# A stack of eight layers: the ternary layer two tiles deep, and another entry into both expert layers

**Trace summary.** One profiled execution on the slowest core, in us unless ns is written; L12 is line 12 of the kernel. 1 busy time (PEld: TensorE's weight loads), 2 busy tenths in 40 slices (PEclk: granted clock), 3 DMA queues, 4 the chain that ended last, 5 costly groups with the idle time before them and its releaser, 6 DMA issues.

```text
span 1474.8 us, 16162 instructions
## 1 busy us (share of the span) xinstructions
PE 1266.2 (86%) x5469; PEld 907.5 (62%) x5469; DVE 1019.6 (69%) x1223; ACT 760.1 (52%) x1652; POOL 545.9 (37%) x314
## 2 busy tenths in 40 slices
PE   8897578999999997869758999999997799998565
PEld 4454266767676664358427777777765688886232
DVE  3769689888989883139749999999953433334544
ACT  3452467777767673433255666666633333332542
POOL 1205435454535330147315433344303455553000
PEclk9999779999999999879889999999996899998886
DMA  2000221212112101033021212222102443440000
GB/s 95 4 4 0 93 68 50 68 50 68 60 59 73 46 11 42 4 88 100 18 107 62 87 64 74 86 86 86 37 0 80 123 114 112 112 115 27 0 11 18
DMA packets 36325, 88.75 MB, mean 60 GB/s; under 512 B 6448, under 2 KB 12224, under 8 KB 35875
## 3 DMA queue, kind: packets, MB, share of 16 engines
q1 hardware_dynamic: 36259, 87.90, 19.2%
HBM read 86.38 MB, written 1.50 MB: 60 GB/s over the span
## 4 chain that ended last, share of the span: by engine, by line
PE 72%; DVE 13%; ACT 7%; issue 4%; DMA 2%; POOL 2%; SPq 0%; DVEq 0%; ACTq 0%; POOLq 0%
PE bank L1645 12%; PE bank L1662 7%; PE bank L846 6%; PE bank L1192 5%; PE bank L826 4%; PE bank L1259 4%; PE bank L856 4%; PE bank L786 4%; PE bank L1205 3%; PE bank L133 2%; PE bank L458 2%; PE bank L818 2%; PE bank L836 2%; PE bank L1247 2%; PE bank L1219 2%
## 5 line engine op out<-in xcount | busy, mean ns | idle before, releaser
L582 POOL TENSOR_TENSOR arena<-arena 128x1024 f32<-128x1024 f32 x64 | 181.7, 2841 | 259.3 <-DVE arena L589 246.8
L589 DVE TENSOR_TENSOR_SCAN arena<-arena 128x1024 f32<-128x1024 f32 x64 | 160.1, 2501 | 3.6 <-POOL arena L582 2.4
L1838 POOL TENSOR_TENSOR arena<-arena 128x512 f32<-128x512 f32 x68 | 95.6, 1411 | 88.9 <-DVE arena L1788 50.3
L596 DVE TENSOR_TENSOR arena<-arena 128x1024 f32<-128x1024 f32 x64 | 123.1, 1924 | 0.1
L1645 PE MATMUL bank<-h_high,w_high 128*128 128x512 f32 x272 | 109.0, 401 | 12.5 <-POOL w_low L1813 12.5
L1773 DVE TENSOR_TENSOR hidden_low<-arena,hidden_high 128x512 fp32r<-128x512 f32 x68 | 55.1, 846 | 89.8 <-ACT hidden_high L1708 89.5
L900 ACT ACTIVATE arena<-bank,arena 128x256 f32<-128x256 f32 x128 | 70.4, 566 | 76.3 <-DVE arena L983 76.3
L1645 PE MATMUL bank<-h_low,w_high 128*128 128x512 f32 x272 | 108.3, 398 | 0.0
L1645 PE MATMUL bank<-h_high,w_low 128*128 128x512 f32 x272 | 107.9, 397 | 0.0
L1788 DVE TENSOR_TENSOR arena<-arena,bank 128x512 f32<-128x512 f32 x68 | 46.1, 686 | 82.5 <-PE bank L1645 80.5
L846 PE MATMUL bank<-arena 128*128 128x256 f32 x256 | 85.5, 508 | 3.4 <-DVE arena L999 2.7
(11 more groups left out here) (286 smaller groups left out, 3456.0 us busy)
## 6 DMA issues: line engine op xcount, KB each, us to landing
arena<-s_bc_dram SPq DMA_DIRECT2D x32, 1024.0 KB, 5.5
arena<-in_l2e_w_dram SPq DMA_DIRECT2D x25, 256.0 KB, 3.5
arena<-in_l_w_dram SPq DMA_DIRECT2D x16, 384.0 KB, 3.1
arena<-l2e_share_dram SPq DMA_DIRECT2D x22, 256.0 KB, 3.9
arena<-l1e_share_dram SPq DMA_DIRECT2D x18, 256.0 KB, 4.1
arena<-in_l_qk_dram SPq DMA_DIRECT2D x16, 256.0 KB, 5.8
arena<-in_l2e_w_dram SPq DMA_DIRECT2D x25, 128.0 KB, 3.2
arena<-in_l1e_w_dram SPq DMA_DIRECT2D x9, 256.0 KB, 3.8
```

The lines of the kernel that those rows point to most:

```text
L582: pool.tensor_tensor(self.fed[e][:, :], self.du[:, e, :], self.bc[n % 2][:, 0, :], ALU.mult).then_inc(self.fed_ready, 1)
L589: dve.tensor_tensor_scan(self.state[e][:, :], self.decay[e][:, :, :].rearrange("p b l -> p (b l)"), self.fed[e][:, :], 0.0, ALU.mult, ALU. ...
L596: eng.tensor_tensor(self.state[e][:, :], self.state[e][:, :], self.bc[n % 2][:, 1, :], ALU.mult).then_inc(self.weighed_ready, 1)
L1838: pool.tensor_tensor(self.hidden[:, t, :], self.gated[:, t, :], self.row_share[s][:, half(t)], ALU.mult).then_inc(self.hidden_ready, 1)
```

**Starting point.**

| what | before |
|---|---|
| median of 3 runs | 1465.73 us |
| the profiled execution's own time | 1476.62 us |
| its span | 1474.8 us, mean granted clock 0.916 |
| TensorE busy | 1266.2 us (86%), 5469 matmuls |
| VectorE busy | 1019.6 us (69%) |
| ScalarE busy | 760.1 us (52%) |
| GpSimd busy | 545.9 us (37%) |
| the chain that ended last | TensorE 72%, VectorE 13%, ScalarE 7%, issue 4%, DMA 2%, GpSimd 2% |

**Computes.**

```python
x = x + L1_ffn(layernorm(x))    # 16 experts of 64 rows, top 4, and a shared one of 64 with a sigmoid gate
...
h = rmsnorm(x)                  # second half of L2_ffn: 16 experts of 176 rows, top 6
probs = softmax(h @ gate_w.T); cw = top6(probs), normalized
routed = sum_e cw[:, e] * (silu(h @ eg[e].T) * (h @ eu[e].T)) @ ed[e].T
shared = (silu(h @ sg.T) * (h @ su.T)) @ sd.T         # 352 rows, weight 1 for every token
out = x + routed + shared
...
# L3_ffn, on x = layernorm(x): weights are scale * {-1, 0, 1}
scale = max(mean(abs(w)), 1e-5); q = clamp(round(w / scale), -1, 1)
h = relu(x @ w1)**2                                    # 1024 wide
xmax = max(max(h, -1), 1e-5)
h = round(h / xmax * 255) / 255 * xmax
out = h @ w2
```

**Patch.** The expert layers make the two parts of `h` with ScalarE and VectorE (`HighLow`, which other layers had already), and ScalarE splits the first weight chunk between the norm's squares and its scale. In the large expert layer the shared expert's 352 rows come first (`lead=352`): the first two chunks are multiplied by ones, and the shares are turned and stored after the second chunk's products instead of after the first's. The second ternary weight is made after the last chunk's VectorE work instead of before it. The ternary layer uses `HighLow` and fp32r products (two for each piece instead of three in bf16), has two of every buffer and bank, turns `x` around the norm's products, and is unrolled. The `y` buffer gets a place of its own.

```diff
 class Norm:
-    def scalar(self, act):
+    def scalar(self, act, between=None):
...
                            ACT.Square).then_inc(self.squares_ready, 1)
+        if between is not None:
+            between(act)
         for t in range(NH):
             act.wait_ge(self.var_ready, t + 1 + self.past["var_ready"])
 class Experts:
     def schedule(self, eng, up, down, shares=None):
         up(0, 0, 0)
-        if shares is not None:
+        if shares is not None and not self.lead:
             shares(eng)
         up(1, 1, 0)
+        if shares is not None and self.lead:
+            shares(eng)
         down(0, 0, 0)
...
     def sync(self, sp):
+        if self.lead:
+            sp.wait_ge(self.low_ready, 1 + self.past["low_ready"])
+            self.load_weights(sp, 2, 0)
         sp.wait_ge(self.share_t_ready, 2 + self.past["share_t_ready"])
         sp.dma_start(self.share_dram[:, :], self.share_t[:, :]).then_inc(self.share_stored, 16)
         sp.wait_ge(self.share_stored, 16 + self.past["share_stored"])
-        for s in range(2):
-            self.load_shares(sp, s, s)
+        if not self.lead:
+            for s in range(2):
+                self.load_shares(sp, s, s)
         def step(n, s):
-            sp.wait_ge(self.low_ready, n + 1 + self.past["low_ready"])
-            self.load_weights(sp, n + 2, s)
+            if n or not self.lead:
+                sp.wait_ge(self.low_ready, n + 1 + self.past["low_ready"])
+                self.load_weights(sp, n + 2, s)
...
     def tensor(self, pe, beside=None, beside_read=None):
-        pe.wait_ge(self.h_low_ready, NH + self.past["h_low_ready"])
+        self.parts.wait(pe)
...
+    def scalar_first(self, act):
+        self.scalar_split(act, 0, 0, 0)
     def vector(...):
         self.schedule(dve, up, down)
+        if beside_end is not None:
+            beside_end(dve)
         dve.wait_ge(self.down_done, self.chunks + self.past["down_done"])
...
     def gpsimd(self, pool):
-        self.ready(pool)
-        for t in range(NH):
-            pool.tensor_copy(c.h_high[:, :, half(t)], c.h[:, :, half(t)]).then_inc(self.h_high_ready, 1)
-            pool.wait_ge(self.h_high_ready, t + 1 + self.past["h_high_ready"])
-            pool.tensor_tensor(c.h_low[:, :, half(t)], c.h[:, :, half(t)], c.h_high[:, :, half(t)].bitcast(F32),
-                               ALU.subtract).then_inc(self.h_low_ready, 1)
...
         split(0, 0)
+        if self.lead:
+            self.free(pool)
+            for s in range(2):
+                pool.memset(self.row_share[s][:, :], 1.0).then_inc(self.ones_ready, 1)
...
-            pool.wait_ge([self.share0_loaded, self.share1_loaded][s],
-                         use * 32 + 32 + self.past[("share0_loaded", "share1_loaded")[s]])
+            if self.lead and isinstance(n, int) and n < 2:
+                pool.wait_ge(self.ones_ready, n + 1)
+            else:
+                pool.wait_ge([self.share0_loaded, self.share1_loaded][s],
+                             use * 32 + 32 * (not self.lead) + self.past[("share0_loaded", "share1_loaded")[s]])
 class NormedExperts:
-        self.norm.scalar(act)
+        self.norm.scalar(act, self.experts.scalar_first)
+        self.parts.scalar(act)
         for g in range(4):
             self.scan.scalar_in(act, g)
 class CausalLayer:
-        self.experts.vector(dve, self.vector_beside)
+        self.experts.vector(dve, self.vector_beside, lambda dve: self.following.vector_weights(dve, 1))
     def vector_beside(self, dve, n):
         if n == 0:
             self.following.vector_weights(dve, 0)
-        if n == self.experts.chunks - 2:
-            self.following.vector_weights(dve, 1)
 class TernaryFFN:
+    def schedule(self, up, middle, down):
+        T = self.TILES
+        for j in range(T + 1):
+            if j < 2:
+                up(j)
+            if j >= 1:
+                middle(j - 1)
+                if j + 1 < T:
+                    up(j + 1)
+                down(j - 1)
...
+        def up(j):     # TensorE
+            if j >= 2:
+                pe.wait_ge(self.relu_ready, 2 * j - 2)
             for n in range(2):
                 for k in range(DC):
-                    for part in range(3):
...
+                    for b, src in enumerate((c.h_high, c.h_low)):
+                        mm = pe.matmul(c.bank[2 * (j % 2) + n][:, :], src[:, k, j * P:(j + 1) * P],
+                                       self.fc[:, k, half(n)], start=k + b == 0, stop=k + b == 2)
                 mm.then_inc(self.up_ready, 1)
...
+        self.norm.tensor_mean(pe)
+        turn_x(0)
+        turn_x(1)
+        self.norm.tensor_var(pe)
+        turn_x(2)
+        turn_x(3)
+        self.norm.wait(pe)
+        self.parts.wait(pe)
+        pe.wait_ge(self.tern_ready, 2)
+        self.schedule(up, turn, down)
...
+        self.norm.scalar(act)
+        copy_x(0)
+        copy_x(1)
+        self.parts.scalar(act)
+        copy_x(2)
+        copy_x(3)
+        self.schedule(up, middle, lambda j: None)
...
+        def up(j):     # VectorE
+            s = j % 2
+            dve.wait_ge(self.relu_ready, 2 * j + 2)
+            dve.tensor_reduce(self.top[s][:, :], self.relu[s][:, :], AX.X, ALU.max).then_inc(self.top_ready, 1)
...
+            dve.tensor_scalar(self.xmax[s][:, :], self.top[s][:, :], self.top[s][:, :], self.floor[:, :], ALU.mult,
+                              ALU.max).then_inc(self.xmax_ready, 1)
+            dve.wait_ge(self.xmax_ready, j + 1)
+            dve.reciprocal(self.inv_xmax[s][:, :], self.xmax[s][:, :]).then_inc(self.inv_ready, 1)
...
+            dve.tensor_scalar(self.shifted[s][:, :], self.sq[s][:, :], self.inv_xmax[s][:, :], self.ROUND, ALU.mult,
+                              ALU.add).then_inc(self.shifted_ready, 1)
...
+            dve.tensor_scalar(self.steps[s][:, :], self.shifted[s][:, :], -self.ROUND, None,
+                              ALU.add).then_inc(self.steps_ready, 1)
...
     def gpsimd(self, pool):
-        pass
+        for j in range(self.TILES):
...
+            pool.tensor_scalar(self.from_steps[s][:, :], self.xmax[s][:, :], self.unit[:, :], None,
+                               ALU.mult).then_inc(self.from_ready, 1)
```

More of the change, by code:

```diff
@@ L1492, with __init__ @@
     EXPERTS = 16
-    def __init__(self, core, name, top_k, chunks, expert_rows, sigmoid_gate, free, ready, x_added):
-        self.free = free
+    def __init__(self, core, name, top_k, chunks, expert_rows, sigmoid_gate, free, ready, parts, x_added, lead=0):
+        self.free, self.parts, self.lead = free, parts, lead
         self.c, self.top_k, self.chunks, self.expert_rows, self.sigmoid_gate = core, top_k, chunks, expert_rows, sigmoid_gate
@@ L1566, in load_shares, with column @@
     def load_shares(self, sp, n, s):
-        first = n * P // self.expert_rows
-        split = min((first + 1) * self.expert_rows - n * P, P)
-        cut = split if split < P else P // 2
+        def column(at):
+            return self.EXPERTS if at < self.lead else min((at - self.lead) // self.expert_rows, self.cols - 1)
+        cut = next((at for at in range(1, P) if column(n * P + at) != column(n * P)), P // 2)
         for at, end in ((0, cut), (cut, P)):
-            row = min((n * P + at) // self.expert_rows, self.cols - 1)
+            row = column(n * P + at)
             sp.dma_start(self.row_share[s][at:end, :], self.share_dram[row:row + 1, :].broadcast_to(
@@ L1685, in scalar_shares, with scalar_split @@
                            ACT.Copy).then_inc(self.share_t_ready, 1)
+    def scalar_split(self, act, n, s, use):
+        act.wait_ge(*loads((self.w0_loaded, self.w1_loaded), self.past, ("w0_loaded", "w1_loaded"), s, use))
+        if not (isinstance(n, int) and n < 2):
+            act.wait_ge(self.up_ready, n * 4 - 4 + self.past["up_ready"])
+        act.activation(self.high[s], self.w[s][:, :], ACT.Copy).then_inc(self.high_ready, 1)
+    def scalar_first(self, act):
+        self.scalar_split(act, 0, 0, 0)
     def scalar(self, act, beside=None):
         c = self.c
[L1690 to L1695, removed]
         def down_high(n, s, use):
@@ L1721, in up @@
             if not (isinstance(n, int) and n == self.chunks - 1):
-                split(n + 1, 1 - s, use + s)
+                self.scalar_split(act, n + 1, 1 - s, use + s)
             for t in range(NH):
@@ L1734, in scalar, with vector @@
         self.schedule(act, up, down, shares)
-    def vector(self, dve, beside=None):
+    def vector(self, dve, beside=None, beside_end=None):
         c, E, T = self.c, self.EXPERTS, TOK // P
@@ L1851, in __init__ @@
         self.norm = Norm(core, "l1f", c.x, c.h, c.eps5[:, 0:1], ready)
-        self.experts = Experts(core, "l1e", 4, 9, 64, True, ready, self.norm.wait, x_added)
+        self.parts = HighLow(core, self.norm)
+        self.experts = Experts(core, "l1e", 4, 9, 64, True, ready, self.norm.wait, self.parts, x_added)
     def sync(self, sp):
@@ L1968, in gpsimd @@
```

(185 more changed lines are left out.)

58 lines of the change are left out of this document (32 added, 26 removed).

**Estimate beforehand.** Three stretches were taken as bound by chains of waits, not engine throughput: ternary layer 35 us, large expert layer 15, small expert layer 6, together 56 us off 1465.73, about 1410 us, between 1397 and 1424.

**Effect.** The kernel now needs 4.0% less time.

The changed kernel takes 1411.81 us (median of 4, 1406.83 to 1415.77) against 1471.56 us (median of 4, 1462.96 to 1477.86): a ratio of 0.9599, 95% interval 0.9549 to 0.9649, or 59 us less with 52 to 66 in the interval. Beside the experiments the kernel before was run seven more times (median 1468.67 us), and once beside the last of them (1465.85 us); one of the seven, 1892.12 us at a granted clock of 0.631, is a slow run that no ratio uses.

What follows compares the result with a forecast made beforehand.

Steps and rivals of the forecast that it cites:

- the tiles' term: Ternary layer's eight tiles: VectorE sets the pace at 4.3 us, plus about 11 us passing through; 41 us instead of 70.8.
- Ahead of the tiles: Ternary layer before its tiles: 3.77 us of transposes leave the chain and the two-stage split becomes one, about 5 us.
- the 35 forecast for this layer: Whole ternary layer: faster tiles and the shorter stretch ahead of them together save 35 us.
- Fewer products: Ternary layer's tiles: 8 up-products instead of 12, counted together with two of each buffer, without a size of its own.
- its strongest counter-case: Ternary tiles: TensorE stays at the low clock, tiles still take 8.9 us; with ScalarE's waits, 1476 us; no separate chance.
- The large expert layer: Large expert layer: earlier first products, down products without the shares' wait, and a later second ternary weight; 15 us saved.
- GpSimd's steps on `h`: Large expert layer's entry: ScalarE and VectorE split in halves, releasing the first products near 1121 instead of 1127.68 us.
- The late second ternary weight: End of the large expert layer: moving the second ternary weight behind the last chunk gives 2 us.
- The waits feared in return: Large expert layer: part of the gain returns as waits for absolute sums and chunk 3's late weights; no separate size.
- The small expert layer: Small expert layer: weight split leaves the chain and up-products start beside the scan's last activations; 6 us saved.
- The other counter-case: Both expert layers: ScalarE waits for first weights before either norm's scale, 5 us each; with low clock, 1476 us.

Runs made afterwards that it cites:

- a run in which the scan's products had the same length: The changed kernel with a third product for each piece in the ternary layer's first multiplication, twelve a tile instead of eight: 1416.31 us.

**Why the prediction was right.**

The kernel got 59 us faster, 4.0% (ratio 0.9599, 0.9549 to 0.9649), and 1410 us had been forecast against 1411.81 measured. The main cause is the order of the ternary layer's tiles, for which two of every buffer make room: VectorE now rounds the next tiles while TensorE and ScalarE finish an earlier one, instead of waiting for it. With VectorE's order alone put back, the buffers, the eight products and everything else kept, the kernel took 1446.94 us, 35 us of the 59, and its tiles 72.5 us against 34.9 with the change and 70.4 before it.

**What bounds the tiles.** The prediction held that a tile passes through all engines before the next, and that VectorE would set the pace. Both are shown. Before, VectorE was busy 32.1 us of 73.0 and waited 30.5 us for its own tile's down products. After, it waits once in the tiles, 2.1 us before the last result, and takes 3.54 us a tile. TensorE is close behind with 3.24 us a tile, and the first half of the chain of waits in the tiles lies on it. The Trainium skill, Perfetto Trace Analysis, section Optimization Strategy, says that the same gap repeating on the engine that should be saturated can mean that there is not enough SBUF or PSUM to allocate the next tile. The trace before agrees in the gap (3.8 us in each of 8 tiles), but here two of every buffer do not close it: with them in place and VectorE's program in the old order it waited 39.3 us in the eight tiles.

**The size of the tiles' term.** 41 us had been forecast for all tiles, 4.3 us a tile and 11 us for the first to pass through; 35.3 were measured. The pace was mis-sized: 3.54 us a tile, which leaves 10.5 us for the passing through. The 4.3 came from VectorE's busy time before, 4.0 us a tile and a margin, but the change also took three of its nine steps in each tile from it, all small ones: VectorE's busy time over the tiles fell to 27.5 us, 3.4 a tile. Ahead of the tiles 5 us had been forecast, and 5.4 were measured (21.5 us from the layer's first transposes to its first tile before, 16.1 from the norm's means after). The forecast took the transposes to leave the chain of waits altogether; about 2 us of them are still in it. Adding the new ternary layer alone to the kernel before took 35 us off (interval 28 to 43), which is the 35 forecast for this layer; in the traces it is more, as said below.

**Fewer products.** They were counted with the depth. By themselves they are worth little: with twelve products again the kernel took 1416.31 us, 4.5 us more, its tiles 40.5 us instead of 34.9, and TensorE then sets the pace at 4.15 us a tile.

**The clock.** The prediction did not count on it, and its strongest counter-case was that TensorE would stay at the low clock. The granted clock over the tiles, a mean of stretches at 1.2 and at 2.4 GHz, rose from 0.76 to 0.91. It fell to 0.70 with the old order of VectorE, in which eight equal products took up to 3.52 us instead of 1.90; before it fell, TensorE had waited for VectorE in each tile, 1.4 us in the first and 3.7 us in the second. The Trainium skill, TensorE: Matmul & The Clock Gate, section Part 1: The HAM clock gate, says that the low clock (1.2 GHz) is the default and activity releases the engine to 2.4 GHz; the runs agree with that direction. So the order pays twice: by an estimate from the rounds of that run, 3.7 us a tile are the order and 1.5 the clock.

**The large expert layer.** 15 us had been forecast. From its norm's products to its first addition to `x` it takes 230.2 us instead of 247.9, 17.7 less. The forecast took 6.7 us of GpSimd's steps on `h` out of its entry; the first product comes only 5.5 us earlier in the changed kernel's trace and 3.3 us in four other runs with the same entry, because the routing products on TensorE, 4.72 us at a granted clock of 0.77 in the first and 7.01 us at 0.50 in the others, now stand there instead. With the shared expert last again the kernel took 1421.20 us, 9.4 us more: the two chunks that need no shares hide the 4.5 us store and the 4.3 us load. The late second ternary weight, for which 2 us had been forecast, saves 1.9 us of the last wait (3.9 to 2.0). The waits feared in return hardly exist: 2.4 us for the absolute sums, as before, and 0.4 us for a late weight.

**The small expert layer.** 6 us had been forecast for taking the first weight split out of the chain of waits. With the split late again, in one execution, and against a run in which the scan's products had the same length, the layer ends about 7 us later. Both expert layers together, by the times of the kernel with the new ternary layer alone (1433.22 us), bring 21.4 us; 15 and 6 had been forecast.

**The other counter-case.** The prediction feared that ScalarE would wait 5 us in each expert layer for the first weights before it forms the norm's scale. ScalarE does split them there, but it waited only 1.0 us for them in the small layer and 1.2 us in the large one, and in neither does the chain of waits pass through that split. In the large layer the scale itself then waited only for TensorE's sums, by the timeline of the changed kernel:

```profile
1104.77 0.69 ACT L151 ACTIVATE squares<-bank,eps 128x512 f32<-128x512 f32 x1 [0.81 <-PE bank L133]
```

The 1476 us of this counter-case do not follow from the prediction's own terms: 10 us of waits and the 30 us of the tiles lost would have given 1450 us, since the other gains would have stayed.

**What stays open.** The ternary layer's stretch, from the large layer's first addition on, is 41.9 us shorter in the traces, and 35 us in the times of the kernel that has it alone; the interval (28 to 43) holds both. The kernel before ran in two groups, seven executions at 1463 to 1469 us and four at 1477 to 1478 us; where the granted clock is on record it is 0.919 to 0.922 in the first and 0.913 in the second. The one with a trace took 1476.62 us at 0.916, near the second group, so its stretches may be long; 8 us of its distance to the trace of the new ternary layer alone lie in code that both have. How much of the 7 us comes from this cannot be said from one trace. Nor was the new order tried with single buffers, or the old order of all engines with two.

**What to carry to other kernels.**

When an engine's busy time in a stage is under half of the stage and the same wait returns in each tile, look at the order of that engine's program first: the step that ends tile j belongs behind the steps that begin later tiles (here j+1 and j+2). Extra buffers make room for that order; here they did not bring the gain while VectorE kept the old one. Then size the new pace by the instructions that the changed program has, not by the busy time of the old one, and look at the engine that comes next: here TensorE, 0.3 us a tile behind. And what needs no result of a round trip through memory (here the shared expert) goes first, so that the trip is hidden.

**What the runs showed that was not expected.**

The same eight products of the scan, in code that no version changed, took 4.24 us at a granted clock of 0.85 in one execution and 7.19 us at 0.50 in another, and moved the start of the layer behind them by 2.9 us. The 32 routing products of the large layer did the same, 4.72 us at 0.77 and 7.01 us at 0.50. A landmark in a single trace is uncertain by that much, so stretches are to be compared between executions in which such products ran alike.
